# Blocking the next pair's x a turn sooner, and residual, statistics and variances in a row in a gated graph network

## The diff under test

In `half`, the next pair's second x is blocked in position 4, no longer in position 5; the one in position 0 stays. After both products r*h in position 5, residual, statistics and variances follow each other, and then come the low parts of r*h; in position 0 they stay between these low parts. The last pair's position 5 has its own branch, which is untouched, and so are the other engines' programs.

```diff
@@ half()
                     add(held_5, X, held_5).then_inc(s_C22, 1)
-                    if fresh and prepare:
+                    if pos == 0 or (pos == POS - 2 and not last):
                         blocks_of_next_x()
                     dve.wait_ge(s_P[3], g)
@@ turn(), if prepare:
                     rh(0)
                     late_node_lo()
                     rh(1)
-                    if final:
+                    if pos == POS - 1:
+                        residual(n)
+                        dve.wait_ge(s_res, nth(n, 1))
+                        statistics(x_res, range(KT))
+                        variances(n, range(KT), KT * n)
+                    if pos == 0:
                         residual(n)
                     rh_lo(0)
-                    if final:
+                    if pos == 0:
                         dve.wait_ge(s_res, nth(n, 1))
                         statistics(x_res, range(KT))
                     rh_lo(1)
-                    if final:
+                    if pos == 0:
                         variances(n, range(KT), KT * n)
                     update(g, i, 0)
```

## What the kernel has to compute

```python
def gnn(x, adj):                       # x: (8, 1024, 256), adj: (1024, 1024)
    h = x
    for _ in range(3):
        a = einsum('nm,bmd->bnd', adj, h)
        av = concatenate([a, a], axis=-1)
        z = sigmoid(lin(av, w3, b3) + lin(h, u3, c3))
        r = sigmoid(lin(av, w4, b4) + lin(h, u3, c3))
        hv = tanh(lin(av, w5, b5) + lin(r * h, u5, c5))
        h = (1 - z) * h + z * hv
    return h
out = layernorm(x + gnn(x, adj), axis=-1)   # (v - mean) / sqrt(var + 1e-5)
```

## Baseline

| what | value |
|---|---|
| median of three runs | 1156.34 us (1155.36 to 1157.14) |
| the profiled execution's own time | 1157.18 us |
| its span | 1155.4 us |
| TensorE matmuls, busy | 1134.5 us (98%), 5145 |
| VectorE, busy | 777.5 us (67%), 1026 |
| ScalarE, busy | 504.9 us (44%), 807 |
| GpSimd, busy | 73.0 us (6%), 100 |
| granted clock of TensorE, mean | 0.996 |

### Its profile

How to read it: one execution, slowest core, us unless ns; L and a number is a source line. 1 busy time by engine, 2 the same in 40 slices (tenths; PEclk the granted TensorE clock), 3 DMA queues, 4 the chain that set the end, 5 groups by cost and what they waited for, 6 DMA issues and landing times.

```text
span 1155.4 us, 14016 instructions
## 1 busy us (share of the span) xinstructions
PE 1134.5 (98%) x5145; PEld 943.1 (82%) x5145; DVE 777.5 (67%) x1026; ACT 504.9 (44%) x807; POOL 73.0 (6%) x100
## 2 busy tenths in 40 slices
PE   9999999999999999999999999999999999999995
PEld 8988888888887888888877888888887888888884
DVE  6984755657777566575787655755777747556576
ACT  6654444444444444444434444444443444444432
POOL 1000000000303000000032000000020300000004
PEclk9999999999999999999999999999999999999998
DMA  9543524416746243263654732623456645144142
GB/s 295 200 120 115 182 67 116 115 68 187 241 155 200 94 144 110 73 183 95 196 166 131 251 110 73 182 72 111 128 167 196 220 128 182 61 123 111 72 146 74
DMA packets 95116, 163.44 MB, mean 141 GB/s; under 512 B 9542, under 2 KB 27472, under 8 KB 95056
## 3 DMA queue, kind: packets, MB, share of 16 engines
q1 hardware_dynamic: 92720, 154.96, 43.7%
q0 software_dynamic: 2064, 7.35, 1.7%
q10 hardware_dynamic: 272, 0.26, 0.1%
HBM read 117.45 MB, written 12.58 MB: 113 GB/s over the span
## 4 chain that ended last, share of the span: by engine, by line
PE 88%; DVE 4%; DMA 3%; POOL 2%; issue 1%; ACT 1%; SPq 0%; POOLq 0%; DVEq 0%; ACTq 0%
PE slot L494 45%; PE slot L504 32%; PE slot L660 9%; DMA out_dram<-x_res 3%; PE slot L528 2%; POOL x_res L467 2%; DMA h_nodes<-in_adj_dram 1%; DVE node_tiles L954 1%; DVE x_res L975 1%; DVE agg L954 0%; POOL rstd L458 0%; PE slot L544 0%; DVE x_in L957 0%; ACT agg L712 0%; DVE rbuf L1035 0%
## 5 line engine op out<-in xcount | busy, mean ns | idle before, releaser
L504 PE MATMUL slot<-adj_ops,node_tiles 128*128 128x512 f32 x1380 | 320.7, 389 | 2.8 <-ACT rbuf L803 2.4
L504 PEld LDWEIGHTS slot<-adj_ops,node_tiles 128*128 128x128 f32 x1380 | 258.8, 188 | 57.7 <-issue 3.2
L954 DVE TENSOR_TENSOR agg<-rbuf,agg 128x512 fp32r<-128x512 f32 x92 | 59.5, 688 | 131.4 <-ACT agg L712 131.3
L504 PE MATMUL slot<-adj_sums,node_tiles 128*128 128x512 f32 x552 | 128.9, 389 | 0.0
L494 PE MATMUL slot<-agg,w4T_hi 128*128 128x512 f32 x384 | 126.3, 390 | 2.2 <-DVE agg L954 2.2
L494 PE MATMUL slot<-node_tiles,u3T_hi 128*128 128x512 f32 x384 | 126.0, 389 | 0.0
L494 PE MATMUL slot<-agg,w5T_hi 128*128 128x512 f32 x384 | 126.0, 389 | 0.0
L494 PE MATMUL slot<-agg,dzT_hi 128*128 128x512 f32 x384 | 126.0, 389 | 0.0
L504 PEld LDWEIGHTS slot<-adj_sums,node_tiles 128*128 128x128 f32 x552 | 103.6, 188 | 21.5
L660 PE MATMUL slot<-agg,u5T_hi 128*128 128x512 f32 x368 | 117.0, 389 | 0.0
L1223 DVE TENSOR_TENSOR rbuf<-rbuf,hT 128x1024 f32<-128x1024 f32 x48 | 58.7, 1224 | 75.5 <-ACT rbuf L782 75.3
(11 more groups left out here) (122 smaller groups left out, 1607.6 us busy)
## 6 DMA issues: line engine op xcount, KB each, us to landing
adj_ops<-saved_A SPq DMA_DIRECT2D x45, 2048.0 KB, 10.2
h_nodes<-rbuf SPq DMA_DIRECT2D x368, 64.0 KB, 5.3
x_in<-in_x_dram SPq DMA_DIRECT2D x7, 1024.0 KB, 10.7
hT<-x_res SPq DMA_DIRECT2D x112, 64.0 KB, 2.0
x_res<-in_x_dram SPq DMA_DIRECT2D x7, 1024.0 KB, 5.7
out_dram<-x_res POOLq DMA_DIRECT2D x7, 1024.0 KB, 10.1
saved_A<-adj_ops SPq DMA_DIRECT2D x2, 2048.0 KB, 14.7
weight_rows<-in_L_gnn_w_w_dram SPq DMA_DIRECT2D x3, 512.0 KB, 11.9
```

The lines of the kernel that those rows point to most:

```text
L504: last = nc.tensor.matmul(ps, node[:, low, cols], mov[:, k, :], start=not adds and k == n == 0, stop=k == KC - 1 and n == 2, skip_group_ch ...
L954: return nc.vector.tensor_tensor(dst, src, hi.bitcast(F32), ALU.subtract)
```

## Timing with the edit

The kernel needs nearly the same time, 0.23% less.

The changed kernel takes 1153.41 us (median of 14 runs, 1152.22 to 1155.59) against 1156.36 us of the kernel before in the same runs: ratio 0.9977, 95% interval 0.9969 to 0.9984, faster by 0.23%. The profiled execution took 1153.61 us with a span of 1151.8 us.

A forecast was written before the change was run, and what follows sets the result against it. The prediction took the kernel to be bound by TensorE, busy for 98% of the span; 2.2 us of waits and three slow restarts of 0.24 us made 2.9 us, so 1156.34 - 2.9 = 1153.4 us, range 1151.8 to 1155.6.

The forecast's parts named there:

- The main cause was the one named: In turns beginning a later pair, VectorE idles 2.36 us before blocking x until x_res is freed, delaying TensorE's low parts.
- The sum: 2.2 us of waits and three slow restarts of 0.24 us, 2.9 us: TensorE's three waits for low parts of the aggregate and slow restarts after them go: 1156.34 - 2.9 = 1153.4 us.
- The store would begin 4 to 5 us sooner: Last position: variances end near 295.6, not 299.5, so the store comes 4 to 5 us sooner, against a 2.36 us wait.
- The load of x_res may come 1.2 us sooner: Last position: exchange of the next x no longer waits for its blocking, so x_res may load 1.2 us sooner, at 294.4.
- The low parts of r*h, now behind the variances, are ready just when TensorE wants them: Last position: first low part of r*h ready at 295.1 to 296.3; TensorE wants it at 296.5, so it just fits.
- The two waits at the return of the loop over pairs stay, 2.4 us: TensorE's 2.4 us of waits put down to the candidate, at the loop's two returns, were expected to stay.
- The store, sooner, could collide with the 2 MB operand load of the same turn, and TensorE stall for 2 us in each pair: Strongest opposing case: shared DMA or late x_res load stalls TensorE about 2 us in three pairs, 1159 us; slower: 0.10.

The follow-up runs named there:

- run 96: Not a follow-up run: "run" is a verb here; the changed kernel's 96 products of r and z take 21.76 us without a break.

## Afterwards

### Why the prediction was right

The prediction gave 1153.4 us (1151.8 to 1155.6), and the kernel took 1153.41 against 1156.36 before.

The main cause was the one named: the three waits of TensorE that the sum counted are gone. x_res is one buffer with two uses: it holds a finished batch until GpSimd has normalised and stored it, and then VectorE blocks the next x into it. In the turn that begins a later pair, VectorE reached that blocking 2.4 to 2.8 us before x_res was free, and the low parts that TensorE reads next stood behind it in VectorE's order; TensorE idled three times, 2.2 us in all, and restarted more slowly. With the variances of the turn before placed ahead of the low parts of r*h that VectorE makes there, x_res is freed 3.0 us sooner in the first pair and 8.8 and 9.1 in the others, and all of this is gone. In the experiments, beside 1156.74 us of the kernel before, that order alone took 1153.91 us (0.9974 of before, the same gain); with everything of the change but the variances put back to their old place it took 1157.03 us (1.0004); and with the old order but only half of each store written, which frees x_res 1.6 us sooner in the first pair, it took 1153.42 us (0.9970). So the cause is shown from three sides.

Point by point:

- *The sum: 2.2 us of waits and three slow restarts of 0.24 us, 2.9 us.* The medians differ by 2.95 us. In the profiles the wait for low parts is gone and the products of r and z run 96 in 21.76 us without a break; before, the 84 of them behind the wait took 0.24, 0.24 and 0.27 us more than at the usual pace. So both terms are borne out. That the total fits to 0.05 us is luck: the interval of the ratio, 0.9969 to 0.9984, is 1.9 to 3.6 us, and the two profiled executions differ by 3.6 us, with 0.9 us of it at the return of the loop, which the sum left out.
- *The store would begin 4 to 5 us sooner.* It began 3.4, 4.7 and 5.0 us sooner in the three pairs. In the first the variances came 4.6 us sooner, but GpSimd's normalisation grew from 6.25 to 7.27 us and the power before it from 1.67 to 2.00. This cost nothing, because much less was needed: with half a store, VectorE still idled 0.8 to 0.9 us before each blocking and TensorE did not wait.
- *The load of x_res may come 1.2 us sooner.* It was issued 0.9 us sooner in the turn (283.19 - 256.08 = 27.1 us after its start in the first pair, before 283.73 - 255.68 = 28.0). Alone it brings nothing: with only the blocking moved to the turn before, the kernel took 1156.74 us (1.0001), since the variances still ended behind the second low part of r*h, which waits for ScalarE. In the change it is a margin. Without it the low parts of r*h were late once, by 0.24 us (24 products in 5.68 us in place of 5.44), too little to show in the time.
- *The low parts of r*h, now behind the variances, are ready just when TensorE wants them.* The first two ran from 295.23 to 296.53, and the products that read them started at 296.88: they fit.
- *The two waits at the return of the loop over pairs stay, 2.4 us.* They stayed, but not in full: 1.5 us in the profile of the changed kernel. With the blocking moved alone they were 1.8 us, with the variances put back 1.9, with the order alone 1.5, with half a store 1.2. Part of that is scatter, since the first two of these kernels gained nothing and yet have less than 2.4. Whether the rest follows from a turn without a stall stays open; no run here isolates it, and the sum did not count it. The Trainium skill ("Runtime: NRT & Kernel Launch", Instruction fetch mechanics) says that a taken branch out of the current window makes the sequencer fetch the target before it goes on; the trace agrees in that a gap stands at both returns and none behind the third pair, where the loop ends and the program runs on, but it does not show the fetch.
- *The store, sooner, could collide with the 2 MB operand load of the same turn, and TensorE stall for 2 us in each pair.* TensorE had no wait for that load. The store went the other way in two pairs: issued 0.9 and 1.2 us ahead of the load it landed in 6.2 us, where before, 3.8 us behind it, it took 10.3; in the first pair, 0.4 us behind it, it took 10.3 (9.9 before). With the order alone every such store was issued 0.4 us behind the load and took 10.1 to 10.2 us. So x_res came free 8.8 to 9.1 us sooner only where the store had passed the load. No run was made to test this, and the gain in time did not depend on it.

### What to carry to other kernels

When TensorE waits for one engine, look at what that engine was idle for just before, and follow it back to the work that released it: here eight columns of variances, 1 us of VectorE, held a buffer through normalisation and store until the next turn, a whole turn away from where the loss appeared. Put the last link of such a chain ahead of work that has slack, and check that slack by the start of its reader. A move that lets a transfer start sooner pays only if the work behind it isn't held by something else.

### What was not expected of the hardware

- What a store took went more with what was issued ahead of it than with its bytes, though no run isolates this. Half of the store landed in 8.2 us at the median, the whole in 10.1: the bytes fell by half, the time by a fifth. In the kernel before, the changed one and the three others that write whole results, 28 stores of 1 MB were issued 0.4 to 3.8 us behind a 2 MB operand load and took 9.7 to 10.8 us until the memset that waits for them; the only two issued ahead of the load, both in the changed kernel, took 6.2 us. The Trainium skill ("DMA: Bandwidth & Descriptors", Anatomy of one DMA) splits a transfer into a fixed part of about 2.0 us and bytes over a rate; by its fit an estimate is 3.2 us for 512 KB and 4.4 for 1 MB. All these stores took longer, with the transfers between partitions in flight at the same time.
- GpSimd's normalisation, eight equal operations of 0.55 us, had single ones of 1.39 to 1.61 us in it: in the first pair three after the change where there were two before, in the other two pairs two, as before. Two of the three, at 300.90 and 303.57, began within 0.05 us of an operation of VectorE over two SBUF operands:

```profile
300.90 1.61 POOL L467 TENSOR_SCALAR x_res<-x_res,rstd,shift 128x256 f32<-128x256 f32 x1
...
303.57 1.61 POOL L467 TENSOR_SCALAR x_res<-x_res,rstd,shift 128x256 f32<-128x256 f32 x1
```
```profile
300.94 1.23 DVE L960 TENSOR_TENSOR rbuf<-rbuf,hT 128x1024 f32<-128x1024 f32 x1 [1.99 <-ACT rbuf L803]
302.27 1.22 DVE L1035 TENSOR_TENSOR rbuf<-rbuf,slot 128x1024 f32<-128x1024 f32 x1
303.52 1.23 DVE L957 TENSOR_TENSOR hT<-hT,rbuf 128x1024 f32<-128x1024 f32 x1
```

  Beside the operation between them, which reads one operand from PSUM, GpSimd's took 0.56 us (the one at 303.03). That is how 1.0 us of the time won was lost again on GpSimd in the first pair. The Trainium skill ("SBUF — State Buffer", Summary: rules for kernel authors) says that with two SBUF inputs on VectorE and a GpSimd operation that reads SBUF the second to issue waits until the first is done; the lines agree with it in that GpSimd is slow beside the two operations with two SBUF operands and not beside the one between them. Which of the two issued first can't be told from starts 0.05 us apart, and no run here was made to test it.
